# Where the late transposes, the router logits and two totals stand between TensorE's channel-mix groups

**Trace summary.** How to read it: one execution, slowest core, us unless ns; L and a number is a source line. 1 busy time by engine, 2 the same in 40 slices (tenths; PEclk the granted TensorE clock), 3 DMA queues, 4 the chain that set the end, 5 groups by cost and what they waited for, 6 DMA issues and landing times.

```text
span 661.1 us, 10386 instructions
## 1 busy us (share of the span) xinstructions
PE 575.3 (87%) x3426; PEld 488.5 (74%) x3426; DVE 538.9 (82%) x955; ACT 407.6 (62%) x652; POOL 212.1 (32%) x159
## 2 busy tenths in 40 slices
PE   1768677998997998988988997989999999999991
PEld 0535453776876877867877775667999999999991
DVE  6896994499698797897896899984988888888860
ACT  3586673467577485593693574445677777677750
POOL 2322420221223202203203202013364765656533
PEclk9979998998999998998998999899999999999996
DMA  8720013010010200100200100716687877878722
GB/s 270 272 68 4 0 65 99 21 63 2 33 32 1 64 0 0 63 0 0 64 1 1 64 0 1 254 21 240 197 249 206 257 220 227 263 193 262 220 25 32
DMA packets 36283, 67.04 MB, mean 101 GB/s; under 512 B 7456, under 2 KB 30240, under 8 KB 31776
## 3 DMA queue, kind: packets, MB, share of 16 engines
q1 hardware_dynamic: 29856, 57.79, 25.8%
q0 software_dynamic: 6144, 8.65, 7.2%
q10 hardware_dynamic: 256, 0.26, 0.2%
HBM read 53.59 MB, written 13.11 MB: 101 GB/s over the span
## 4 chain that ended last, share of the span: by engine, by line
PE 49%; DVE 18%; issue 17%; ACT 8%; POOL 5%; DMA 1%; SPq 0%; DVEq 0%; POOLq 0%; ACTq 0%
PE pair L277 9%; PE pair L279 9%; PE pair L278 9%; POOL rounded L466 4%; PE pair L874 2%; PE pair L892 2%; DVE rounded L1317 2%; DVE arena L1324 2%; PE pair L887 2%; PE pair L888 2%; PE pair L912 1%; ACT h L662 1%; PE pair L864 1%; PE pair L1061 1%; ACT h L665 1%
## 5 line engine op out<-in xcount | busy, mean ns | idle before, releaser
L277 PE MATMUL pair<-rounded 128*128 128x256 f32 (+1 forms) x640 | 201.3, 315 | 0.2 <-DVE rounded L1621 0.2
L279 PE MATMUL pair<-rounded 128*128 128x256 f32 (+1 forms) x640 | 195.9, 306 | 0.0
L278 PE MATMUL pair<-rounded 128*128 128x256 f32 (+1 forms) x640 | 195.8, 306 | 0.0
L466 POOL TENSOR_TENSOR rounded<-arena,rounded 128x512 fp32r<-128x512 f32 (+1 forms) x40 | 69.8, 1760 | 260.8 <-DVE rounded L1400 142.5
L277 PEld LDWEIGHTS pair<-rounded 128*128 128x128 f32 x640 | 123.1, 192 | 5.7 <-issue 1.4
L279 PEld LDWEIGHTS pair<-rounded 128*128 128x128 f32 x640 | 122.8, 192 | 5.5
L278 PEld LDWEIGHTS pair<-rounded 128*128 128x128 f32 x640 | 122.9, 192 | 5.3 <-issue 1.0
L800 ACT ACTIVATE arena<-pair,arena 128x256 f32<-128x256 f32 x128 | 53.7, 471 | 54.1 <-PE pair L279 54.1
L535 POOL DMA_INDIRECT y<-arena,idx_s x30 | 62.4, 2079 | 16.6 <-POOL idx_s L531 12.1
L887 PE MATMUL pair<-rounded 128*128 128x512 f32 x128 | 54.2, 423 | 12.2 <-ACT rounded L617 4.4
L888 PE MATMUL pair<-rounded 128*128 128x512 f32 x128 | 52.0, 406 | 0.0
(11 more groups left out here) (219 smaller groups left out, 1217.3 us busy)
## 6 DMA issues: line engine op xcount, KB each, us to landing
zT<-in_fc SPq DMA_DIRECT2D x32, 1024.0 KB, 7.8
zT<-in_x SPq DMA_DIRECT2D x16, 256.0 KB, 4.4
token_rows<-arena SPq DMA_DIRECT2D x8, 512.0 KB, 3.0
y<-arena SPq DMA_DIRECT2D x8, 512.0 KB, 2.9
arena<-in_x SPq DMA_DIRECT2D x7, 512.0 KB, 3.5
arena<-in_fc_b SPq DMA_DIRECT2D x16, 128.0 KB, 4.1
arena<-in_w_proj SPq DMA_DIRECT2D x1, 1280.0 KB, 7.6
arena<-in_w_fk SPq DMA_DIRECT2D x1, 1024.0 KB, 6.9
```

The costliest lines, as they stand in the source:

```text
L277: nc.tensor.matmul(o, wh, xh, start=start, stop=False)
L278: nc.tensor.matmul(o, wh, xl, start=False, stop=False)
L279: return nc.tensor.matmul(o, wl, xh, start=False, stop=stop)
L466: G.tensor_tensor(lo, v, hi.bitcast(F32), ALU.subtract).then_inc(done, 1)
```

**Starting point.**

| | before |
|---|---|
| time, median of 3 runs | 665.36 us (663.29 to 668.03) |
| time of the profiled execution | 662.86 us |
| its span | 661.1 us |
| TensorE busy | 575.3 us, 87% of the span |
| VectorE busy | 538.9 us, 82% |
| ScalarE busy | 407.6 us, 62% |
| GpSimd busy | 212.1 us, 32% |

**Task.**

```python
def _L0_attn_ref(x, ...):
    x = _ln(x, ln1_g, ln1_b)
    x = x + _time_mix_block(x, ...)        # keys, values, receptance, scan, output
    x = _ln(x, ln2_g, ln2_b)
    x = x + _channel_mix_block(x, ...)     # sigmoid(xm @ Fr.T) * (square(relu(xm @ Fk.T)) @ Fv.T)
    return x

def _L0_ffn_ref(x, ...):
    ...
    logits = xn @ router_weight.T + router_bias
    probs = jax.nn.softmax(logits, axis=-1)
    _, idx = jax.lax.top_k(logits.T, top_k)     # 256 tokens for each of 16 experts
    xe = xn[idx]
    ...

x = L0_attn_x                                    # 8 x 512 x 256
xn = _layernorm(x, axis=-1)
x = x + _L0_attn_ref(xn, ...) + _L0_ffn_ref(xn, ...)
```

**Modification.** In pass 1 TensorE does the logits of sequences 3 to 7 and the transposes of sequences 4 to 7 one at a time behind groups 0, 1, 3, 4, 5 and 6 of the channel mix, where the transposes of 4 to 7 and the logits of 4 to 7 stood behind groups 5 to 7 and the logits of 3 ahead of the pass. ScalarE's copies move with them, and VectorE's statistics and normalising of sequences 4 to 7 move to earlier places. In the later passes the fourth total goes from group 5 to group 6, and the fifth from group 7 to a place behind the last group, into K_ in place of V_; the wait for its reading moves from ahead of the attention output to ahead of the next keys.

```diff
-TOTALS = (1, 3, 4, 5, 7)
+TOTALS = (1, 3, 4, 6)
...
 # ScalarE, setup and pass
             logits(2)
-            logits(3)
+            xm2_high(0)
+            receptance(1)
             act.wait_ge(fv_in, 16)
             for i in range(2):
...
-            xm2_high(0)
-            receptance(1)
...
-                    if second(b) and f == 6:
-                        channels(4)
+                    if second(b):
+                        if f == 0:
+                            logits(3)
+                        elif f == 1:
+                            channels(4)
+                        elif 3 <= f <= 5:
+                            logits(f + 1)
+                            channels(f + 2)
+                        elif f == 6:
+                            logits(7)
...
                 if second(b):
-                    channels(5)
-                    logits(4)
-                    channels(6)
-                    logits(5)
-                    channels(7)
-                    logits(6)
-                    logits(7)
                     for i in range(2):
                         act.wait_ge(lg_stored[i], 8 * NSEQ)
...
 # TensorE, ffn, step_total, setup and pass
                     if first_of(b):
-                        if f == 5:
+                        if f == 0:
+                            logits(3)
+                        elif f == 1:
                             stage_a(4)
+                        elif 3 <= f <= 5:
+                            logits(f + 1)
+                            stage_a(f + 2)
                         elif f == 6:
-                            logits(4)
-                            stage_a(5)
-                        elif f == 7:
-                            logits(5)
-                            stage_a(6)
-                            logits(6)
-                            stage_a(7)
                             logits(7)
...
-                total(V_[:, 0, 0:1]).then_inc(total_done, 1)
+                total(V_[:, 0, 0:1] if i < 4 else K_[:, 0, 0:1]).then_inc(total_done, 1)
...
-            logits(3)
-            pe.wait_ge(lg_ready, 4)
+            pe.wait_ge(lg_ready, 3)
             receptance(1)
...
                 if second(b):
                     pe.wait_ge(zT_ready, NSEQ)
+                elif more:
+                    pe.wait_ge(relu_done, HF * b - 1)
+                    step_total(b - 1, 4)
                 else:
                     pe.wait_ge(total_read, 2 * b - 2)
                 attention_out(b, k)
                 hidden_out(b - 1, HF - 2)
                 hidden_out(b - 1, HF - 1)
                 if more:
+                    if not second(b):
+                        pe.wait_ge(total_read, 2 * b - 2)
                     key(b + 1)
...
 # VectorE, decide, wkv, setup and pass
-                o = K_[:, 1, 0:1] if i == STEPS - 1 else V_[:, 0, 0:1]
+                o = K_[:, i - (STEPS - 2), 0:1] if i >= STEPS - 2 else V_[:, 0, 0:1]
...
-                    second_variance(3 if second(b) else 2)
+                    second_variance(4 if second(b) else 2)
...
                     low(1)
-                    bn(6)
-                    bn(7)
-                    first_variance(4)
-                    low(2)
-                    scales(3)
-                    dve.wait_ge(fv_low, 2)
-                    normalise(4)
-                    second_variance(4)
                     normalise(5)
+                    scales(4)
...
+                low(2)
                 if second(b):
-                    low(3)
-                else:
-                    low(2)
+                    normalise(6)
...
-                if not second(b):
-                    low(3)
+                low(3)
+                if second(b):
+                    normalise(7)
...
             mix2(0)
+            dve.wait_ge(x_in[3], 128)
+            bn(4)
+            bn(5)
+            first_variance(3)
+            scan_keys(1)
+            second_variance(3)
             for i in range(2):
                 dve.wait_ge(fv_high, i + 1)
...
-            scan_keys(1)
-            dve.wait_ge(x_in[3], 128)
-            bn(4)
-            bn(5)
-            first_variance(3)
+            scales(3)
+            normalise(4)
+            bn(6)
+            bn(7)
+            first_variance(4)
...
                 wkv(b)
-                if second(b):
-                    scales(4)
-                    normalise(6)
-                    normalise(7)
                 if more:
```

More of the change, by code:

```diff
@@ L870, in logits @@
                     pe.wait_ge(lg_ready, b - 1)
-                if b == 4:
+                if b == 3:
                     pe.wait_ge(thf_ready, 1)
```

**Predicted.** With TensorE (87% busy) and VectorE (82%) both close to the bound, later passes were to give 13.5 us and the first pass 5.5 us: 665.4 - 13.5 - 5.5 = 646.4 us. Predicted 647 us, range 640 to 656 us.

**After the run.** New time over old: 0.9626, so faster.

The changed kernel takes 639.75 us (638.44 to 640.94, four runs), the kernel before, timed beside it, 664.33 us. The ratio is 0.9626 with a 95% interval of 0.9573 to 0.968: 3.7% faster.

What follows compares the result with a forecast made beforehand.

Steps and rivals of the forecast that it cites:

- both terms of the sum: Two gains in different stretches of the span: 13.5 us in the five later passes and 5.5 us in the first pass.
- What bounds the later passes: Later passes: TensorE busy 87%, VectorE 82% of the span, both close to the bound; TensorE stands still mainly at two places.
- The size of that term: Five later passes: 2.7 us a pass after small new waits, 13.5 us in all.
- the allowance for new waits: Later passes: small new waits, given no size of their own, bring the gain to 2.7 us a pass.
- The cap: Later passes: VectorE follows only as far as it waits for TensorE, 2.12 us before second norm, 1.43 us before clamp.
- the two totals' waits: Later passes: 8.9 us before the fourth total, 8.6 us before the attention output; TensorE could gain 3.5 us a pass.
- The first pass: Hidden copies give up to 6.9 us, VectorE work ahead of the first hidden group takes some back; 5.5 us counted.
- hidden copies and one slow logits product: First pass: waits of 3.00, 1.11 and 1.11 us and a 3.57 us product (others 1.89) give up to 6.9 us.
- The strongest way to the other side: VectorE bounds later passes, moved normalising delays the first hidden group by what the chain saves; 664 us; within 1%: 0.11.
- the wait of 3.71 us ahead of the first hidden product: First pass: TensorE waits 3.71 us for the first hidden group, ahead of the chain of transposes, copies and logits.

**Why the prediction was right and where it was wrong.**

The prediction was 647 us with a range of 640 to 656 us. The measured 639.75 us is faster, as forecast, but lies just below the range: both terms of the sum were too small. By the start of the attention output, read in one pass after the other, the later passes gained 16.0 us and not 13.5 us, the first pass 7.4 us and not 5.5 us. That is 4.4 us of the 6.65 us between the sum, 646.4 us, and the measured time; the remainder is within the spread of the kernel before, 661.5 to 668.0 us over four runs.

The main cause of the outcome is the moved totals. With them alone the kernel took 647.73 us, 16.4 us under the kernel before; with the first pass's reordering alone it took 656.72 us, 7.4 us under. The two act in different stretches and add to 23.8 of the 24.6 us, as the prediction had it.

- **What bounds the later passes: right.** TensorE and VectorE waited for each other at two places in a pass. With the fifth total out of the PSUM pair that the attention output writes, and the fourth a group later, TensorE's 17.5 us of waits there are gone but for 1.4 us.
- **The size of that term: too small.** The prediction took TensorE's waits, 3.5 us a pass, as what could go, let VectorE follow by at most the 2.12 and 1.43 us that it had idled in one pass, and put the gain at 2.7 us a pass "after small new waits", 13.5 us in five passes. From the attention output of pass 1 to that of the last pass the kernel gained 16.0 us, 3.2 us for each of the five passes. The step that failed is the allowance for new waits, some 0.8 us a pass, for which no row was given: TensorE's waits at the totals fell by 16.1 us, about the whole gain, and what is left or new there is 1.4 us ahead of the fifth total and 0.9 us for low parts of hidden groups, under 0.5 us a pass. The cap was too low as well, as it was read from one pass, but 3.2 us lies under it: over five passes VectorE had waited 15.8 us ahead of the statistics of the second norm and 7.2 us ahead of the clamp of the keys, 4.6 us a pass and up to 4.5 us in a single wait. All of that is gone; not all of it is gain, as VectorE's busy time rose by 3.8 us (538.9 to 542.7 us): the hidden low parts take 762 ns in the mean in place of 708 ns, and in the pass that was looked at one takes 1.79 us while GpSimd's subtraction runs.
- **That the two totals' waits are separate gains: not so.** The prediction added TensorE's two waits, for the fourth count and for the reading of the fifth total, to 3.5 us a pass and named no order between them. With the fourth total alone moved, the kernel took 675.54 us, 11.4 us slower than before; with the fifth alone, 652.53 us, 11.6 us faster. TensorE that no longer waits for the fourth count only comes sooner to the wait for the fifth reading, stands there for 4.57 us in one piece, and the granted clock falls to 0.50 behind it. With that stretch filled by 36 transposes whose result nobody reads the clock stayed at 1.00 and the kernel took 667.5 us. The sum held for the change because it makes both moves.
- **The first pass: a net near the forecast by luck, of two terms that were both too small.** Forecast were up to 6.9 us from hidden copies and one slow logits product, less some 1.4 us for VectorE work ahead of the first hidden product (the first one with Fv in the pass), 5.5 us net; measured were 7.4 us net by the start of the attention output. The gain: from the first hidden product to the attention output the kernel before took 39.3 us and the changed one 29.5 us, 9.8 us less. TensorE stood still for 8.7 us there before and for 0.8 us after; the prediction had counted 5.2 us of it, and left out mainly these two waits of the kernel before, for a low part and for a copy:

```profile
91.84 0.73 PE L921 MATMUL pair<-rounded 128*128 128x512 f32 x2 [1.26 <-DVE rounded L1317]
...
98.69 1.89 PE L874 MATMUL pair<-zT,rwn 128*16 128x512 f32 x4 [1.99 <-ACT zT L583]
```

The slow logits product of 3.57 us had run in a stretch, 105 to 115 us, with a granted clock of 0.83 in the mean; none of the changed kernel's takes more than 1.89 us. The cost: the first hidden product began at 82.04 us in place of 79.64 us, 2.4 us later, behind a wait of 5.44 us, and the granted clock behind that wait fell to 0.57. With VectorE's statistics of the last two sequences put back behind the second low part of pass 1 the kernel took 633.33 us, and the attention output of pass 1 started at 104.4 us, 7.1 us sooner than with the change as it is. So the moved statistics cost 7.1 us by that mark (6.4 us of the time), and the first pass's reordering without them is worth 14.5 us.
- **The strongest way to the other side**, that VectorE becomes the bound and the moved normalising eats the gain, so that the time is 664 us: it came in part. In a later pass of the changed kernel VectorE is busy for 41.06 of 43.56 us, but TensorE for 42.66 us; and the later start of the first hidden product took 2.4 of the 9.8 us gained behind it.

The prediction took the wait of 3.71 us ahead of the first hidden product as a length only. The clock behind each wait belongs to its price: the Trainium skill, "TensorE: Matmul & The Clock Gate", Part 1, says that the array's clock has the two states 1.2 and 2.4 GHz, set by how busy TensorE has been. The traces here agree: 421 ns a transpose behind the wait of 4.57 us, 273 ns where it was filled.

**What to carry to other kernels.**

Two waits of one engine on another, one behind the other in a pass, are not two savings: taking away the first may only lengthen the second, so take away the one nearest to the end of the chain first, and check the first again then. A long wait of TensorE costs its length and then the clock behind it, and two short ones that add up to about the same may cost less. Work moved ahead of a wait (here the statistics) is paid for with both. Take a cap such as "what the other engine idles" from the list of waits over all passes, not from one pass of the timeline (here 4.6 us a pass, where one pass showed 3.55 us), and take nothing off it for new waits without a row that shows one.

**What the runs showed of the hardware.**

A wait of 4.57 us let the granted clock fall to 0.50, and the eight transposes behind it took 1.97 us in place of 1.09 us. In the kernel before, the passes from 165.5 and from 211.7 us (us, busy times, clock) each have a wait of 1.79 us for the fourth count and then one for the reading of the fifth total:

```profile
165.50:212.00 46.50, 41.97 (x215) 34.61 (x216) 40.06 (x69) 32.15 (x51) 9.61 (x7) 1.00 0.07 23
211.70:258.00 46.30, 43.36 (x213) 35.62 (x213) 40.41 (x68) 28.81 (x45) 9.79 (x6) 0.96 0.07 23
```

In the first the clock stayed at 1.00 and the second wait was 2.39 us long; in the other it was 0.66 from 250 to 255 us, behind the wait for the fourth count, and the second wait was 0.79 us. Both took about the same time: in these two passes the slow stretch was taken out of a wait that lay ahead anyway.

VectorE's mixing instruction (two tensors in SBUF) took 1.85 us beside GpSimd's subtraction and 0.75 us without it. The Trainium skill, "SBUF — State Buffer", "SBUF: two separate sides", says that VectorE and GpSimd share a port pair which one of them holds for a whole instruction while the other stands still, for instructions of VectorE with two SBUF inputs too, where GpSimd's reads SBUF. The trace agrees in size: 1.10 us longer beside an instruction of 1.26 us. By that rule whoever starts first keeps the ports; in the records VectorE starts at 214.14 us and GpSimd at 214.18 us, and VectorE is still the longer one. In a pass of the changed kernel they start at 200.15 and 200.20 us, the mixing instruction keeps its 0.75 us, and the low part behind it is the longer one, with 1.79 us. So a gap of 0.04 or 0.05 us in the records does not decide who came first.
